# A recurrent attention scan: exponentials and attention's sum in PSUM, block form by two matmuls, next-state weight in bf16 parts

## What was changed

The exponentials go to PSUM instead of SBUF. VectorE no longer writes them spread into a block form of 32x128; it writes 32x64 weights, and two fp32 matmuls with 0/1 matrices of the even and the odd samples replace the transpose and make the block form. The sum over attention's two columns goes to PSUM. The bias of W_comb goes into the sum by a matmul of its own (`brow`, `high_cols`) at its start. The rectified sum is written as two fp16 parts, and W_ih becomes three bf16 parts: three matmuls with the high part, two with the low one, in place of one fp32 matmul. W_comb's token half becomes two fp16 parts instead of three bf16 ones. On TensorE the token's part of the logits moves behind the hidden matmuls, and all attention matmuls behind the logits. Some preparation is added ahead of the scan, on VectorE a column bound for the scale among it.

```diff
@@ constants, GpSimd
-            own(pool.memset(parity[:], 0.0))
-            for k in range(BG // 2 + 1):
-                own(pool.affine_select(out=parity[:], in_=parity[:], compare_op=ALU.not_equal, fill=1.0,
-                                       base=-2 * k, pattern=[[-1, 2], [0, NS]], channel_multiplier=1))
+            own(pool.memset(odd_even[:], 0.0))
+            for i in range(2):
+                own(pool.tensor_copy(odd_even[:, i, i::2], ident[0:BG, i:BG:2]))
...
@@ preparation, VectorE
             dve.wait_ge(s_wsq, 16)
+            dve.wait_ge(s_w, 16 * 7)
+            dve.wait_ge(s_const, 1)
             own.do(tsc(absw.bitcast(U32), W["WcaT"].bitcast(U32), MAGNITUDE, None, ALU.bitwise_and))
             own.do(dve.memset(mB, 1.0))
+            own.do(dve.memset(onesM, 1.0))
+            own.do(dve.memset(high_cols[:], 0.0))
+            own(tsc(absx.bitcast(U32), W["WcxT"].bitcast(U32), MAGNITUDE, None, ALU.bitwise_and))
+            own.do(dve.memset(high_cols[:, :, 0], 1.0))
+            own(tsc(absx, absx, XHAT_BOUND, None, ALU.mult))
+            own(tsc(b_cs[:].bitcast(U32), COL["b_comb"].bitcast(U32), MAGNITUDE, None, ALU.bitwise_and))
+            own(stt(absx, ident[:], b_cs[:], absx, ALU.mult, ALU.add))
...
@@ the scan, VectorE
-                    stt(spread[b][:], expd[b][:].unsqueeze(1).to_broadcast([BG, 2, NS]), rsum[b][:],
-                        parity[:], ALU.mult, ALU.mult).then_inc(S(f"spread_ready{b}"), 1)
+                    tsc(weight[b][:], psE[b], rsum[b][:], None, ALU.mult).then_inc(S(f"weights_ready{b}"), 1)
                 if end:
                     dve.wait_ge(S(f"attended{a}"), ta_)
-                    own(dve.tensor_reduce(comb[a][:], psC[a].rearrange("p (b k) -> p b k", k=2), AX_X, ALU.add))
-                    tsc(comb[a][:], comb[a][:], b_cs[:], 0.0, ALU.add, ALU.max)\
+                    own(dve.tensor_reduce(psS[a], psC[a].rearrange("p (b k) -> p b k", k=2), AX_X, ALU.add))
+                    tsc(comb16[a][:, 0], psS[a], 0.0, None, ALU.max).then_inc(S(f"comb_ready{a}"), 1)
+                    wait_apart(dve, S(f"comb_ready{a}"), ta_ * 2 - 1)
+                    stt(comb16[a][:, 1], psS[a], 0.0, comb16[a][:, 0], ALU.max, ALU.subtract)\
                         .then_inc(S(f"comb_ready{a}"), 1)
@@ the scan, ScalarE
-                    act.activation(expd[b][:], psL[b], ACT.Exp, bias=nmax[b][:], accum_out=esum[b][:])\
+                    act.activation(psE[b], psL[b], ACT.Exp, bias=nmax[b][:], accum_out=esum[b][:])\
                         .then_inc(S(f"exp_ready{b}"), 1)
@@ the scan, TensorE
             def pair(a, ta_, b, tb_, end, begin):
+                if b is not None:
+                    wait_apart(pe, S(f"weights_ready{b}"), tb_ + 1)
+                    for i in range(2):
+                        last = mm(psT[b][i * NS:(i + 1) * NS], weight[b][:], odd_even[:, i], start=True, stop=True)
+                    last.then_inc(S(f"turned{b}"), 1)
+                if end:
+                    wait_apart(pe, S(f"comb_ready{a}"), ta_ * 2 - 1)
+                    for i in range(3):
+                        mm(psH[a], WP["WihT"][:, i], comb16[a][:, 0], start=False, stop=False, skip_group_check=True)
+                    wait_apart(pe, S(f"comb_ready{a}"), ta_ * 2)
+                    for i in range(2):
+                        last = mm(psH[a], WP["WihT"][:, i], comb16[a][:, 1], start=False, stop=(i == 1),
+                                  skip_group_check=True)
+                    last.then_inc(S(f"hidden_ready{a}"), 1)
                 if begin:
                     mm(psL[a], ident[:, a * BG:(a + 1) * BG], one(XL, ta_), start=True, stop=False)
-                if b is not None:
-                    wait_apart(pe, S(f"spread_ready{b}"), tb_ + 1)
-                    pe.transpose(psT[b], spread[b][:].rearrange("b a l -> b (a l)"),
-                                 ident[0:BG, 0:BG]).then_inc(S(f"turned{b}"), 1)
-                if end:
-                    pe.wait_ge(S(f"comb_ready{a}"), ta_)
-                    mm(psH[a], W["WihT"], comb[a][:], start=False, stop=True, skip_group_check=True)\
-                        .then_inc(S(f"hidden_ready{a}"), 1)
-                if b is not None:
-                    attention(b, tb_, range(0, 5))
-                if begin:
                     pe.wait_ge(S(f"h_ready{a}"), ta_ + 1)
                     mm(psL[a], h[a][:], wat[:, 1, :], start=False, stop=True).then_inc(S(f"logits_ready{a}"), 1)
                 if b is not None:
-                    attention(b, tb_, range(5, BG // 2))
+                    attention(b, tb_, range(BG // 2))
...
-                    for i in range(3):
-                        mm(psC[a], WP["WcxT"][:, i], x_t, start=(i == 0), stop=False, skip_group_check=True)
+                    mm(psC[a], brow[:], high_cols[:].rearrange("p b k -> p (b k)"), start=True, stop=False,
+                       skip_group_check=True)
+                    for i in range(2):
+                        mm(psC[a], WP["WcxT"][:, i], x_t, start=False, stop=False, skip_group_check=True)
```

More of the change, by code:

```diff
@@ L49 @@
 VELTKAMP = 4097.0
+XHAT_BOUND = 12.0
 SQ = ["WcxT", "WcaT", "WihT", "WhhT", "WoT", "wk", "wvT", "wu", "wqT", "w1", "w2"]
@@ L169, in program @@
         mhalf = sb("mhalf", [P, TPG])
-        parity = sb("parity", [BG, 2, NS])
+        odd_even = sb("odd_even", [BG, 2, BG])
         b_h = sb("b_h", [P, 1])
@@ L195, in program @@
         h16 = [sb(f"h16{g}", [P, 2, BG], F16) for g in range(2)]
-        WP = {n: sb(n + "_parts", [P, 3, C], BF16) for n in ("WcxT", "WhhT")}
+        WP = {n: sb(n + "_parts", [P, 3, C], BF16) for n in ("WhhT", "WihT")}
+        WP["WcxT"] = sb("WcxT_parts", [P, 2, C], F16)
+        comb16 = [sb(f"comb16{g}", [P, 2, BG], F16) for g in range(2)]
+        b2 = sb("b2_parts", [P, 2])
+        brow = sb("brow", [2, C], F16)
+        high_cols = sb("high_cols", [2, BG, 2], F16)
         comb = [sb(f"comb{g}", [P, BG]) for g in range(2)]
         awb = [sb(f"awb{g}", [P, BG, 2], F16) for g in range(2)]
-        expd, spread, nmax, esum, rsum = (
+        weight, nmax, esum, rsum = (
             [sb(f"{n}{g}", [BG] + more) for g in range(2)] for n, more in (
-                ("expd", [NS]), ("spread", [2, NS]), ("nmax", [1]), ("esum", [1]), ("rsum", [1])))
+                ("weight", [NS]), ("nmax", [1]), ("esum", [1]), ("rsum", [1])))
         ring = [[sb(f"ring{i}{u}", [P, 512]) for u in range(2)] for i in range(5)]
@@ L207, in program @@
         absw, mB, srow, irow = (ring[2][0][:, i * C:(i + 1) * C] for i in range(4))
-        wpr = ring[2][1][:, 0:C]
+        onesM, absx = (ring[2][1][:, i * C:(i + 1) * C] for i in range(2))
         gw1, gwq, gwv, wq_rows = (a16[:].rearrange("p j i -> p (j i)")[:, i * C:(i + 1) * C] for i in range(4))
@@ L1241, in program @@
         psT = [bank[2 + g][:, 0:BG] for g in range(2)]
+        psE = [bank[2 + g][0:BG, NS:2 * NS] for g in range(2)]
+        psS = [bank[2 + g][:, P:P + BG] for g in range(2)]
         psC = [bank[4 + g][:, 0:2 * BG] for g in range(2)]
@@ L1287, in _ @@
             pool.wait_ge(s_wsq, 16)
[L1288 to L1293, removed]
+            for name, scaled in (("WhhT", 0), ("WihT", 4)):
+                if scaled:
+                    pool.wait_ge(S("dve_prepared"), scaled)
+                part = WP[name]
+                own(pool.tensor_copy(part[:, 0], W[name]))
+                own(pool.tensor_tensor(pr, W[name], part[:, 0], ALU.subtract))
+                own(pool.tensor_copy(part[:, 1], pr))
+                own(pool.tensor_tensor(part[:, 2], pr, part[:, 1], ALU.subtract))
             pool.nop().then_inc(S("pool_prepared"), 1)
@@ L1464, in _ @@
             own(dve.tensor_copy(part[:, 0], W["WcxT"]))
-            own(tt(wpr, W["WcxT"], part[:, 0], ALU.subtract))
-            own(dve.tensor_copy(part[:, 1], wpr))
-            own.do(tt(part[:, 2], wpr, part[:, 1], ALU.subtract))
+            own.do(tt(part[:, 1], W["WcxT"], part[:, 0], ALU.subtract))
+            own.do(tt(b_h[:], COL["b_ih"], COL["b_hh"], ALU.add))
             for n in range(3):
@@ L1471, in _ @@
             own(dve.tensor_copy(scol[:], bank[7][:, C:C + 1]))
[L1472 to L1476, removed]
+            own.do(dve.reciprocal(icol[:], scol[:]))
+            tsc(W["WihT"], W["WihT"], scol[:], None, ALU.mult).then_inc(S("dve_prepared"), 1)
+            own.sync()
+            own(tt(b_cs[:], COL["b_comb"], icol[:], ALU.mult))
+            own(dve.tensor_copy(h16[0][:, 0, 0:1], b_cs[:]))
+            own(dve.tensor_copy(b2[:, 0:1], h16[0][:, 0, 0:1]))
+            tt(b2[:, 1:2], b_cs[:], b2[:, 0:1], ALU.subtract).then_inc(S("dve_prepared"), 1)
             for n in range(3):
@@ L1479, in _ @@
                 ew_low(n)
+            dve.wait_ge(S("pe_prepared"), 3)
+            own.do(dve.tensor_copy(brow[:], bank[7][0:2, 2 * C:3 * C]))
             low_x(6)
@@ L1613, in _ @@
             pe.wait_ge(S("dve_prepared"), 1)
```

(6 more changed lines are left out.)

## What the kernel has to compute

```python
def step(carry, x):
    h, stopped = carry
    stop = jnp.logical_or(stopped, jnp.mean(x) == 0)
    logits = jnp.concatenate([x, h]) @ W_attn.T + b_attn
    aw = jax.nn.softmax(logits)
    applied = aw @ enc
    comb = jax.nn.relu(jnp.concatenate([x, applied]) @ W_comb.T + b_comb)
    h_new = jnp.tanh(comb @ W_ih.T + b_ih + h @ W_hh.T + b_hh)
    out = h_new @ W_out.T + b_out
    out = jnp.where(stop, jnp.zeros_like(out), out)
    h = jnp.where(stop, h, h_new)
    return ((h, stop), out)
...
x = x + _L0_xcond_ref(_layernorm(x, axis=-1), cond_1024, ctx_1024, ...)
```

## Where the time went without the edit

| | |
|---|---|
| time, median of 3 | 1243.88 us (1243.22 to 1245.37) |
| profiled execution, its time | 1244.54 us |
| its span | 1242.8 us |
| TensorE (PE) busy | 1011.7 us, 81% |
| VectorE (DVE) busy | 805.6 us, 65% |
| ScalarE (ACT) busy | 557.9 us, 45% |
| GpSimd (POOL) busy | 587.3 us, 47% |
| scan, about | 59 to 479 us |
| granted TensorE clock in the scan, 62 to 478 us | 0.50 |

### Profiler output for the unedited kernel

One profiled execution on the slowest core, in us unless ns is written; L12 is line 12 of the kernel. 1 busy time (PEld: TensorE's weight loads), 2 busy tenths in 40 slices (PEclk: granted clock), 3 DMA queues, 4 the chain that ended last, 5 costly groups with the idle time before them and its releaser, 6 DMA issues.

```text
span 1242.8 us, 32744 instructions
## 1 busy us (share of the span) xinstructions
PE 1011.7 (81%) x10207; PEld 805.6 (65%) x10207; DVE 805.6 (65%) x3133; ACT 557.9 (45%) x1662; POOL 587.3 (47%) x1140
## 2 busy tenths in 40 slices
PE   2799999999999987768681575766667999999998
PEld 1777777767777766653361454545456888888887
DVE  7754555555555554487779898989974555555555
ACT  5533333333333333546555788878764222222222
POOL 4199877777777744602229567584791000000000
PEclk9955555555555555657896787878756999999999
DMA  4000000000000001010400000000000000000000
GB/s 178 1 1 0 0 0 0 0 0 0 0 0 0 0 0 51 1 69 0 169 1 1 2 1 1 2 1 2 1 1 1 9 8 0 8 8 8 8 8 8
DMA packets 3878, 17.13 MB, mean 14 GB/s; under 512 B 1008, under 2 KB 1136, under 8 KB 3056
## 3 DMA queue, kind: packets, MB, share of 16 engines
q1 hardware_dynamic: 3824, 16.52, 3.5%
HBM read 14.42 MB, written 2.10 MB: 13 GB/s over the span
## 4 chain that ended last, share of the span: by engine, by line
PE 27%; DVE 13%; POOL 9%; issue 4%; ACT 2%; DVEq 1%; ACTq 0%; POOLq 0%
PE bank L1195 14%; PE bank L1188 9%; DVE bn L431 2%; DVE R L729 2%; POOL rs L444 2%; POOL rs L518 2%; POOL ring L527 1%; DVE mv L435 1%; DVE ring L717 1%; PE bank L1057 1%; POOL nm L442 1%; POOL ve L443 1%; DVE ring L663 1%; DVE ring L662 1%; DVE attn_top L706 1%
## 5 line engine op out<-in xcount | busy, mean ns | idle before, releaser
L976 ACT ACTIVATE ring<-bank 128x512 f32<-128x512 f32 x128 | 76.7, 599 | 217.6 <-PE bank L1195 212.4
L1195 PE MATMUL bank<-zT_high_,weights_halves 128*128 x512 | 166.1, 406 | 6.5 <-DVEq L305 3.3
L1640 PE MATMUL bank<-awb,W1B 128*128 128x4 f16 x4096 | 150.2, 167 | 0.5 <-DVE awb L1506 0.5
L1640 PEld LDWEIGHTS bank<-awb,W1B 128*128 128x128 f16 x4096 | 131.2, 105 | 24.4 <-issue 21.7
L1581 ACT ACTIVATE h<-bank,b_h 128x32 f32<-128x32 f32 x128 | 36.8, 287 | 233.0 <-PE bank L1655 233.0
L791 DVE TENSOR_TENSOR ring<-ring,bank 128x512 f32<-128x512 f32 x128 | 88.0, 688 | 70.9 <-ACT ring L976 36.8
L1188 PEld LDWEIGHTS bank<-W1B,ring 128*128 128x128 f32 x1024 | 122.9, 192 | 4.3
L1188 PE MATMUL bank<-W1B,ring 128*128 128x128 f32 x1024 | 123.3, 275 | 0.0
L1509 DVE TENSOR_REDUCE nmax<-bank 32x1 f32<-32x64 f32 x128 | 27.2, 213 | 133.9 <-PE bank L1661 133.9
L779 DVE SCALAR_TENSOR_TENSOR X<-bank,R,X 128x128 f32 x256 | 72.1, 344 | 63.3 <-PE bank L1188 63.3
L1195 PEld LDWEIGHTS bank<-zT_high_,weights_halves 128*128 128x128 f32 x512 | 93.4, 192 | 24.4 <-issue 7.5
(11 more groups left out here) (351 smaller groups left out, 2398.4 us busy)
## 6 DMA issues: line engine op xcount, KB each, us to landing
X<-x_dram SPq DMA_DIRECT2D x4, 512.0 KB, 5.8
R<-ctxT_dram SPq DMA_DIRECT2D x1, 2048.0 KB, 12.7
R<-ctx_tok_dram SPq DMA_DIRECT2D x1, 2048.0 KB, 7.7
R<-condb_dram SPq DMA_DIRECT2D x1, 2048.0 KB, 7.8
W1B<-wgu_dram SPq DMA_DIRECT2D x1, 2048.0 KB, 13.4
out_dram<-X SPq DMA_DIRECT2D x8, 256.0 KB, 2.0
W1B<-wgf_dram SPq DMA_DIRECT2D x1, 1024.0 KB, 5.2
W1B<-wdn_dram SPq DMA_DIRECT2D x1, 1024.0 KB, 15.3
```

Of the source, the lines that this page charges most:

```text
L976: act.activation(ring[f][e % 2][:], bank[f][:], ACT.Silu).then_inc(S("ffn_silu"), 1)
L1195: last = mm(ps, wgu2[w_][:, e, at:at + P], zT2[z_][:, ds(n * 512, 512)], start=(i == 0), stop=(i == 2))
L1640: last = mm(psC[g][:, 4 * p:4 * p + 4], EWp[i][:, g * (BG // 2) + p, :], awb[g][:, 2 * p:2 * p + 2, :].rearrange("p b k -> p (b k)"), star ...
```

## Measured

Faster: a run takes 1.5% less time than it did.

The change took the kernel from 1243.79 to 1225.45 us (medians of four runs each; ratio 0.985, 95% interval 0.9833 to 0.9867): 18.3 us less, against a forecast of 1230 us within 1224 to 1239. The execution profiled here has a time of 1223.46 us and a span of 1221.7 us. It is the fastest of its four and its scan starts earlier than in any other trace of this study (57.9 us; the seven others 58.6 to 61.7); its span is 21.1 us shorter than that of the trace before, 2.8 us more than the medians differ by.

The account below looks back on a forecast made before the run. The prediction took the scan's loop of waits, with TensorE nearly full, as the bound until GpSimd sets the end: 16 us won less 1.5 for preparation, about 14 us, giving 1230 us, range 1224 to 1239 with 8 chances in 10.

Parts of the forecast that it names:

- five short hidden matmuls: In the scan's turn, replacing the 0.64 us fp32 hidden matmul: about 0.35 us less, starting partly before the remainder is ready.
- The turn, forecast as 3.0 to 3.15 us: One pass of the scan's loop, logits to logits: from 3.29 us to 3.0 to 3.15, ending the scan 18 to 37 us earlier.
- The weights on VectorE: In the scan's turn, weights shrinking from 32x128 to 32x64: from 0.42 us to about 0.2 us.
- The subtraction for the low part: One VectorE operation added to the turn's chain of waits: about 0.2 us more.
- The second turning matmul: An added fp32 matmul on TensorE in the turn: about 0.3 us, mostly while VectorE still sums.
- the overlap of the engines: In the turn, turning runs mostly during VectorE's sum and the next logits' start fills the tanh's wait; no size given.
- the 16 us that GpSimd had to spare: At the scan's end, GpSimd's 18.3 us gap less some 2 us that follow anyway: about 16 us can be won.
- The other outcome that the forecast priced: In the scan's loop, 0.9 us added against 0.8 gone: 3.39 us a turn, kernel 1257 us; slower had chance 0.05.
- GpSimd as the new end: After the scan VectorE waits for GpSimd's stop-test sums, so about 16 us can be won before GpSimd sets the end.
- GpSimd's work starts with the scan and isn't touched: GpSimd's stop-test sums beside the scan: claimed unchanged by the change, ending at 462.1 us before it.
- the forecast's 14 us: The whole kernel's predicted gain: 16 us at the scan's end less 1.5 us of delay ahead of it.
- The 1.5 us for preparation: Eight small VectorE operations ahead of the scan, said to delay both the scan and GpSimd's work by about 1.5 us.

## Review

### Why the prediction was right, and which of its steps was not

**The main cause.** The scan's turn got shorter, from 3.27 us on average ((474.56 - 62.55)/126) to 2.99, by the five short hidden matmuls in place of the fp32 one and by VectorE's operands in PSUM; and GpSimd's stop test took over the end of the stage. At the end of the scan VectorE now waits 14.48 us for GpSimd's sums. With 30 of these sums left out, the changed kernel takes 1212.03 us instead of 1225.45, while the kernel before gains only 2 us by the same cut. So the change is worth 30.1 us where GpSimd doesn't set the end, and GpSimd's work left 18.3 of them in the time.

**The turn, forecast as 3.0 to 3.15 us, came out at 2.99; that owes something to luck.** The five short hidden matmuls were to save 0.35 us; they take 0.39 us with the wait between the parts, where one fp32 matmul took 0.64, so 0.25. The weights on VectorE were to fall from 0.42 to 0.2 us and take 0.27. The subtraction for the low part, forecast at 0.2, takes 0.19. The second turning matmul, forecast at 0.3, adds only 0.14 (0.42 us for both against 0.28 for the transpose). As measured these terms add up to 0.07 us less, and the turn lost 0.28: the overlap of the engines, which the forecast named without a size, and the end of the collisions below, which it didn't have, made up the rest, and how that divides is not shown. The forecast time hardly hung on this, as a turn shorter by 0.13 us or more gives the 16 us that GpSimd had to spare. The other outcome that the forecast priced, a turn of 3.39 us and 1257 us, did not come.

**The terms don't act singly, though the forecast added them as if they did.** The turn is held by TensorE's row or by VectorE's, whichever is later. On the kernel before, TensorE's new order alone gives 3.23 us a turn and 1239.18 us. The changed kernel without the sums but with the fp32 hidden matmul has 3.23 too, and 1242.35 us: TensorE is busy for 99% of the time and reaches the hidden matmul 0.25 us after its input is ready. With the split hidden matmul but exponentials, weights and attention's sum back in SBUF it has 3.24 and 1243.54 us: the matmul waits for VectorE. Only with both is it 2.99 to 3.00, and 1212.03 us. What the two fp16 parts of W_comb's token half and the bias matmul add to this was not measured.

**Nearly half of the turn's gain is the end of a collision with GpSimd that the forecast left out.** Before the change a turn took 3.27 us beside GpSimd's work and 3.14 once that was over (in the kernel before without the 30 sums, (473.89 - 439.33)/11); after it, 2.99 in both cases. So 0.13 of the 0.28 us are the collision. With exponentials, weights and attention's sum back in SBUF on the changed kernel it is 3.26 beside GpSimd and 3.05 after. The spread alone went from 340 to 434 ns beside GpSimd, and the operations on the rectified sum take 245 to 261 ns from SBUF beside GpSimd and 191 to 192 from PSUM. The Trainium skill has the rule, on the page SBUF — State Buffer, section Who interferes with whom: a VectorE instruction with two SBUF inputs, or in a mode that uses both ports, shares a port with a GpSimd instruction that reads SBUF, and one of the two waits; one with at most one SBUF input outside these modes does not. The traces agree: the split of the hidden state, whose two inputs still lie in SBUF after the change, takes 277 ns on average beside GpSimd, and 169 ns after GpSimd's end in the changed kernel without the 30 sums.

**GpSimd as the new end was right in place and size.** Of its 18.3 us to spare about 16 were to be won; the gap went from 18.34 to 1.56 us, 16.8 us.

**The step that failed: "GpSimd's work starts with the scan and isn't touched".** It was touched. Up to the last quotient it needs 368.0 us instead of 372.2. The same 672 operations are busy for 290.9 us instead of 295.1, and the time between them stays at 77.1: the operations themselves got shorter. With the weights' path undone GpSimd needs 370.1 us, with attention's sum in SBUF as well 372.1: the collisions cost GpSimd too, and once it sets the end, these 4.2 us count. That is the largest term between the forecast's 14 us and the measured 18.3, but not a full account: in the two profiles the gap, GpSimd's shorter work and the earlier start add up to 22.2 us at the next stage's start, more than the medians differ by.

**The 1.5 us for preparation are 1.25 on VectorE, and not to be seen at the scan's start.** VectorE's seven added operations (20.7 to 21.8 us in the trace after) hold up the large maximum behind them: it starts 1.53 us after the preparation of the scale begins, where 0.28 us passed before. The start of GpSimd's scan work scatters by more: 58.95, 60.20 and 59.03 us in three traces without them, 57.91, 58.59, 59.52, 59.71 and 61.72 in five with them. In the trace after VectorE begins this preparation at 20.32 us, in the trace before at 21.99; that outweighs the 1.25 us.

### What to carry to other kernels

When a loop is shortened, look at what runs beside it and must be done at its end: its finish time limits the gain, here to 18 of 30 us. Where VectorE and GpSimd work at the same time, try VectorE's small operands in PSUM; here that took the collisions from both, 0.13 us a turn and 4.2 us of GpSimd's work, and the second counted because GpSimd was the next to set the end. In a loop held by two rows of nearly equal length, undoing one part of a change can show the whole gain lost, as either part did here (30.3 and 31.5 of 30.1 us), and a part without the other shows none: neither is the part's own worth.

### What was not expected of the hardware

The collision is not one-sided: a turn lost 0.13 us of its 3.27, and GpSimd 4.2 of 372 us. One trace shows how far it can go: with the hidden matmul back in fp32, one split of the hidden state, 0.17 us alone, lasted 3.90 us, from 81.01 to 84.91, while 32 operations of GpSimd followed each other without a pause until 84.86; TensorE waited 3.19 us for it, and the turn took 6.64 us. Reading from PSUM cost these small operations next to nothing: the 128x32 parts took 0.18 and 0.19 us from SBUF once GpSimd was done, and 0.19 us from PSUM at any time. The granted TensorE clock stayed at 0.50, the lower of its two levels (1.2 GHz), through the scan before and after, while TensorE's busy share in it rose from 93% (335.4 of 360 us, 62 to 422 us) to 99% (357.0 of 360).
